# Attention values in block form, softmax sums and weighted values with features on partitions

### Which function is being tuned?

```python
def _attention(x, W_q, W_k, W_v, W_o):          # 16 heads of 16 features, 64 tokens a sequence
    q = split(x @ W_q.T)
    k = split(x @ W_k.T)
    v = split(x @ W_v.T)
    attn = softmax(scale * einsum('bnqd,bnkd->bnqk', q, k), axis=-1)
    o = einsum('bnqk,bnkd->bnqd', attn, v)
    return o.transpose(0, 2, 1, 3).reshape(b, l, dm) @ W_o.T
...
x = x + a_alpha * _attention(_ada_rmsnorm(x, t, attn_gamma_w, attn_beta_w), W_q, W_k, W_v, W_o)
x = x + f_alpha * _swiglu(_ada_rmsnorm(x, t, ffn_gamma_w, ffn_beta_w), gate_w, hidden_w, out_w, out_b)
```

### What does the change do?

- The values are projected per sequence and per half of the heads, two 64-column tiles of the array side by side, so that the result already lies on the partitions of `vB`. ScalarE evicts it there in two instructions of 64 partitions each, after GpSimd's clear of `vB`. The four copies by DMA and the columns of ones are gone.
- The softmax sums come from a product of their own: the fixed matrix `both` (128 x 32, ones in the rows of each head) with the exponentials, in four 32-column strips, into all 128 x 512 elements of `r0`. VectorE inverts them whole.
- The weighing has the values as the stationary operand, in 32-column strips, and gives features on partitions. The transposes and ScalarE's eviction are gone; VectorE's product writes `oT`.
- The selectors that spread the per-sequence vectors over the tokens have 8 copies in place of 4, so 128 rows in place of 64.
- The lists of the engines are otherwise in the same order; `clear_values(0)` stands on GpSimd where it stood.

```diff
-COPIES = 4
+COPIES = 8
...
-        vB = [place(f"vB_{g}", [P, GB, 3, P], F32, attn_at[g] + 6144) for g in range(GROUPS)]
-        vT = [place(f"vT_{g}", [P, PAIRS, D], F32, attn_at[g] + 12288) for g in range(GROUPS)]
-        o_n = place("o_n", [P, PAIRS, D], F32, up_hi_at + 14336)
-        oT = place("oT", [P, HALVES, GT], F32, up_at + 14336)
+        vB = [place(f"vB_{g}", [P, GB, 8, 2, 16], F32, attn_at[g] + 6144) for g in range(GROUPS)]
+        rec = [place(f"rec_{g}", [P, 2 * GT], F32, attn_at[g] + 10240) for g in range(GROUPS)]
+        oT = [place(f"oT_{g}", [P, HALVES, GT], F32, attn_at[g] + 12288) for g in range(GROUPS)]
...
-                def place_v(g):
-
-                    sp.wait_ge(v_taken, g + 1)
-                    sp.wait_ge(zero_ready, (g + 1) * 3)
-                    for bp in range(2):
-                        for hp in range(2):
-                            dst = vB[g][hp * L:(hp + 1) * L].rearrange("p (a e) h n -> p a e h n", e=2)[:, :, bp, hp]
-                            src = vT[g][bp * L:(bp + 1) * L].rearrange("p a (h n) -> p a h n", h=2)[:, :, hp]
-                            sp.dma_start(dst, src).then_inc(v_put[g], 16)
...
                     pool.wait_ge(up_val, GROUPS * UP_CHUNKS * 2)
                     nc.gpsimd.memset(vB[g][:], 0.0).then_inc(zero_ready, 1)
-                    for hp in range(2):
-                        pool.wait_ge(zero_ready, 3 * g + 1 + hp)
-                        at = vB[g][span(hp, L), :, 2].rearrange("p b (t d) -> p b t d", d=16)[:, :, :, hp]
-                        nc.gpsimd.memset(at, 1.0).then_inc(zero_ready, 1)
-                    pool.wait_ge(zero_ready, 3 * g + 3)
...
                 def v_part(g):
 
                     act.wait_ge(proj, (g + 1) * 3)
-                    nc.scalar.activation(vT[g][:].rearrange("p a (h j d) -> p (a h) j d", h=2, j=8),
-                                         q_bank[g][:].rearrange("p (a h d j) -> p (a h) j d", a=PAIRS, h=2, j=8), ACT.Copy).then_inc(v_taken, 1)
+                    act.wait_ge(zero_ready, g + 1)
+                    for hp in range(2):
+                        at = span(hp, L)
+                        nc.scalar.activation(vB[g][at, :, :, hp], q_bank[g][at].rearrange("p (b d j) -> p b j d", b=GB, j=8),
+                                             ACT.Copy).then_inc(v_taken, 1)
...
-                def take_oT(g):
-
-                    act.wait_ge(o_turned, g + 1)
-                    if g:
-                        act.wait_ge(ya_ready, g)
-                    nc.scalar.activation(oT[:].rearrange("p t n -> p (t n)"), r1[:], ACT.Copy).then_inc(oT_ready, 1)
...
-                def normalize(g, pair):
-
-                    n = g * PAIRS + pair
-                    dve.wait_ge(o_ready, n + 1)
-                    if n >= 2:
-                        dve.wait_ge(o_norm, n - 1)
-                    bank = r[pair][:, 0:384].rearrange("p (t n) -> p t n", n=48)
-                    nc.vector.reciprocal(rec[:, pair], bank[:, :, 32:34]).then_inc(o_rec, 1)
-                    dve.wait_ge(o_rec, n + 1)
-                    if g:
-                        dve.wait_ge(o_turned, g)
-                    nc.vector.tensor_tensor(o_n[:, pair].rearrange("p (t h d) -> p t h d", h=2, d=16),
-                                            bank[:, :, 0:32].rearrange("p t (h d) -> p t h d", h=2),
-                                            rec[:, pair].unsqueeze(3).broadcast_to([P, 8, 2, 16]), ALU.mult).then_inc(o_norm, 1)
+                def invert_sums(g):
+
+                    dve.wait_ge(sums_ready, g + 1)
+                    nc.vector.reciprocal(rec[g][:], r0[:]).then_inc(o_rec, 1)
+
+                def normalize(g):
+
+                    dve.wait_ge(o_ready, g + 1)
+                    dve.wait_ge(o_rec, g + 1)
+                    nc.vector.tensor_tensor(oT[g][:].rearrange("p t (a n) -> p a t n", a=PAIRS), r1[:].rearrange("p (a t n) -> p a t n", a=PAIRS, t=HALVES),
+                                            rec[g][:].rearrange("p (a t n) -> p a t n", a=PAIRS, t=HALVES), ALU.mult).then_inc(oT_ready, 1)
...
-                        pe.wait_ge(v_taken, g)
+                        pe.wait_ge(v_taken, 2 * g)
...
                 def project_v(g):
 
                     pe.wait_ge(q_taken, g + 1)
-                    for a in range(PAIRS):
+                    for b in range(GB):
                         for k in range(HALVES):
-                            mm = nc.tensor.matmul(q_bank[g][:, span(a, D)], n_f[g][:, k, span(a, P)], qkvo[:, 2, k], start=(k == 0), stop=(k == HALVES - 1))
+                            for hp in range(2):
+                                mm = nc.tensor.matmul(q_bank[g][span(hp, L), span(b, P)], n_f[g][:, k, span(b, L)], qkvo[:, 2, k, span(hp, P)],
+                                                      start=(k == 0), stop=(k == HALVES - 1), tile_position=(0, hp * L))
                     mm.then_inc(proj, 1)
...
-                def weigh(g, pair):
-
-                    if pair == 0:
-                        pe.wait_ge(sexp, 2 * (g + 1))
-                        pe.wait_ge(v_put[g], 64)
+                def sum_weights(g):
+
+                    pe.wait_ge(sexp, 2 * (g + 1))
                     if g == 0:
-                        if pair == 0:
-                            pe.wait_ge(k_taken, 4)
-                        else:
-                            pe.wait_ge(v_taken, 2)
-                    elif pair == 0:
+                        pe.wait_ge(k_taken, 4)
+                    else:
                         pe.wait_ge(ya_scaled, 1)
-                    else:
+                    for s in range(4):
+                        mm = nc.tensor.matmul(r0[32 * s:32 * s + 32, :], both, pr[g][:, span(s, 512)], start=True, stop=True, tile_position=(0, 32 * s))
+                    mm.then_inc(sums_ready, 1)
+
+                def weigh(g):
+
+                    pe.wait_ge(v_taken, 2 * GROUPS)
+                    if g:
                         pe.wait_ge(oT_ready, 1)
                     p_ = pr[g][:].rearrange("p (s i n) -> p s i n", s=4, i=4)
-                    for t in range(HALVES):
-                        for s in range(4):
-                            for e in range(2):
-                                at = (t * 4 + s) * 48
-                                mm = nc.tensor.matmul(r[pair][e * L:(e + 1) * L, at:at + 48], p_[:, s, pair * 2 + t, e * L:(e + 1) * L],
-                                                      vB[g][:, pair * 2 + e, :, span(t * 4 + s, 16)], start=True, stop=True)
+                    for i in range(4):
+                        for e in range(2):
+                            for s in range(4):
+                                mm = nc.tensor.matmul(r1[32 * s:32 * s + 32, i * P + e * L:i * P + (e + 1) * L],
+                                                      vB[g][:, i // 2 * 2 + e, i % 2 * 4 + s].rearrange("p h d -> p (h d)"),
+                                                      p_[:, s, i, span(e, L)], start=True, stop=True, tile_position=(0, 32 * s))
                     mm.then_inc(o_ready, 1)
-
-                def turn_o(g):
-
-                    for i in range(PAIRS):
-                        pe.wait_ge(o_norm, g * PAIRS + PAIRS)
-                        for t in range(HALVES):
-                            mm = nc.tensor.transpose(r1[:, t * GT + i * P:t * GT + (i + 1) * P], o_n[:, i, span(t, P)], ident)
-                    mm.then_inc(o_turned, 1)
 
                 def output(g):
 
                     pe.wait_ge(oT_ready, g + 1)
                     for i in range(PAIRS):
                         for k in range(HALVES):
-                            mm = nc.tensor.matmul(r0[:, span(i, D)], oT[:, k, span(i, P)], qkvo[:, 3, k], start=(k == 0), stop=(k == HALVES - 1))
+                            mm = nc.tensor.matmul(r0[:, span(i, D)], oT[g][:, k, span(i, P)], qkvo[:, 3, k], start=(k == 0), stop=(k == HALVES - 1))
...
-                weigh(0,0)
-                weigh(0,1)
+                sum_weights(0)
+                weigh(0)
...
-                turn_o(0)
...
-                weigh(1,0)
-                weigh(1,1)
+                sum_weights(1)
+                weigh(1)
                 gate_value(0,0)
-                turn_o(1)
```

More of the change, by code:

```diff
@@ L124, in build @@
         sm = sb("small_sb", [P, SMALL])
-        ident, parity = sm[:, IDENT:IDENT + P], sm[:, PARITY:PARITY + 2]
+        ident, parity, both = sm[:, IDENT:IDENT + P], sm[:, PARITY:PARITY + 2], sm[:, BOTH:BOTH + 32]
         bd, condT = sm[:, BD:BD + 1], sm[:, CONDT:CONDT + NB]
@@ L197, in build @@
         mT = sb("mT", [P, P])
-        rec = sb("rec", [P, PAIRS, 8, 2])
         l_stats, l_mv = sb("l_stats", [P, TILES, 6]), sb("l_mv", [P, TILES, 2])
@@ L233, in build @@
         zero_ready, proj, q_taken, k_taken, v_taken = (sem(n) for n in ("a_zero", "a_proj", "a_q_taken", "a_k_taken", "a_v_taken"))
-        v_put = by_group("a_v_put")
```

(18 more changed lines are left out.)

### What did one profiled run look like?

How to read it: one execution, slowest core, us unless ns; L and a number is a source line. 1 busy time by engine, 2 the same in 40 slices (tenths; PEclk the granted TensorE clock), 3 DMA queues, 4 the chain that set the end, 5 groups by cost and what they waited for, 6 DMA issues and landing times.

```text
span 152.7 us, 3244 instructions; the slowest of 8 cores (147.3 to 152.7 us)
## 1 busy us (share of the span) xinstructions
PE 138.2 (90%) x1247; PEld 106.8 (70%) x1247; DVE 91.8 (60%) x228; ACT 81.0 (53%) x163; POOL 27.2 (18%) x28
## 2 busy tenths in 40 slices
PE   7379998999999999999399998998999999999950
PEld 7359685667666568669294666974797799988830
DVE  0088656898985466610024657296446449998973
ACT  3169448746388967666405667655443442430610
POOL 1200031000000000794003220399530000000000
PEclk9955999999999999999959999999999999999998
DMA  3974599999562989989972895999998139200011
GB/s 74 248 270 116 137 308 356 345 324 350 176 249 71 294 260 242 314 192 303 268 245 58 303 368 92 291 409 352 303 318 230 27 68 217 38 0 4 0 69 69
DMA packets 12407, 31.89 MB, mean 209 GB/s; under 512 B 1380, under 2 KB 7400, under 8 KB 9960
## 3 DMA queue, kind: packets, MB, share of 16 engines
q1 hardware_dynamic: 11960, 30.64, 65.5%
q10 hardware_dynamic: 432, 1.05, 2.6%
HBM read 28.54 MB, written 2.62 MB: 204 GB/s over the span
## 4 chain that ended last, share of the span: by engine, by line
PE 66%; DMA 17%; DVE 5%; SPq 4%; issue 3%; ACT 3%; DVEq 0%
PE score L1324 11%; DMA up_raw<-in_upT 10%; PE score L1326 9%; PE score L1325 9%; PE gen_bank L1427 9%; DMA gin<-in_genW 7%; PE r L1460 5%; PE score L1454 2%; PE r L1550 2%; PE r L1484 2%; PE r L1440 2%; PE r L1370 2%; SPq L331 2%; PE r L1636 2%; DVE up_lo L864 2%
## 5 line engine op out<-in xcount | busy, mean ns | idle before, releaser
L621 ACT ACTIVATE gout<-gen_bank 128x512 f32<-128x512 f32 x16 | 9.5, 595 | 17.4 <-PE gen_bank L1427 17.3
L1324 PE MATMUL score<-n_hi,ff_hi 128*128 128x256 f32 x64 | 18.6, 291 | 0.0
L1325 PE MATMUL score<-n_lo,ff_hi 128*128 128x256 f32 x64 | 17.9, 280 | 0.0
L1326 PE MATMUL score<-n_hi,ff_lo 128*128 128x256 f32 x64 | 17.9, 280 | 0.0
L1427 PE MATMUL gen_bank<-gin,gen_cond 128*32 128x512 f32 x128 | 17.0, 604 | 0.9 <-DMA gin<-in_genW 0.7
L435 POOL TENSOR_TENSOR ff_lo<-ff_raw,ff_hi 128x1024 fp32r<-128x1024 f32 x4 | 9.6, 2418 | 44.4 <-ACT ff_hi L502 44.4
L1324 PE MATMUL score<-up_hi,n_hi 128*128 128x512 f32 x32 | 13.8, 433 | 0.7 <-DVE up_lo L864 0.7
L1324 PEld LDWEIGHTS score<-n_hi,ff_hi 128*128 128x128 f32 x64 | 12.0, 188 | 2.6 <-issue 1.7
L1092 DVE TENSOR_TENSOR f_lo<-f_h,f_hi 128x256 fp32r<-128x256 f32 x16 | 10.1, 642 | 5.5 <-ACT f_hi L678 5.5
L1325 PE MATMUL score<-up_lo,n_hi 128*128 128x512 f32 x32 | 12.8, 400 | 0.0
L1326 PE MATMUL score<-up_hi,n_lo 128*128 128x512 f32 x32 | 12.6, 393 | 0.0
(11 more groups left out here) (188 smaller groups left out, 314.8 us busy)
## 6 DMA issues: line engine op xcount, KB each, us to landing
gin<-in_genW SPq DMA_DIRECT2D x16, 1024.0 KB, 8.4
ff_raw<-in_ffT SPq DMA_DIRECT2D x4, 512.0 KB, 11.8
generated<-gout SPq DMA_DIRECT2D x32, 64.0 KB, 4.3
up_raw<-in_upT SPq DMA_DIRECT2D x3, 512.0 KB, 8.2
down_raw<-in_downT SPq DMA_DIRECT2D x1, 1024.0 KB, 12.7
qkvo<-in_qkvoT SPq DMA_DIRECT2D x1, 1024.0 KB, 14.1
out_raw<-in_outT SPq DMA_DIRECT2D x1, 1024.0 KB, 20.3
wd<-generated SPq DMA_DIRECT2D x2, 512.0 KB, 8.2
```

What stands on the lines that cost most here:

```text
L621: nc.scalar.activation(gout[:, f % 2, t % FLUSH], gen_bank[:], ACT.Copy).then_inc(gen_taken, 1)
L1324: nc.tensor.matmul(out_, w_hi, a_hi, start=start, stop=False, skip_group_check=quiet)
L1325: nc.tensor.matmul(out_, w_hi, a_lo, start=False, stop=False, skip_group_check=quiet)
L1326: return nc.tensor.matmul(out_, w_lo, a_hi, start=False, stop=stop, skip_group_check=quiet)
```

### How long did it take before?

| | |
|---|---|
| time, median of 3 | 153.29 us (152.9 to 153.59) |
| span of the profiled execution, core 2, the slowest | 152.7 us |
| spans of cores 0 to 7 | 151.2, 147.7, 152.7, 149.0, 152.6, 147.3, 148.0, 150.8 us |
| mean granted clock of cores 2 and 4 | 0.962, 0.966 |
| busy on core 2: PE, DVE, ACT, POOL | 138.2 (90%), 91.8 (60%), 81.0 (53%), 27.2 us (18%) |
| PE busy between 66 and 76 us: cores 2, 4 | 7.67, 10.00 us |
| PE busy between 84 and 120 us: cores 2, 4 | 34.81, 32.97 us |
| core 2 between 76.2 and 80 us: granted clock | 0.55 |
| PE, one tile of generation: four strips of 512 columns | 1.06 us (17.0 us over 16) |
| PE, 48 score matmuls in strips, group 1, at 80.76 us | 0.99 us |
| chain that ended last: PE, DMA | 66%, 17% of the span |

### What happened to the run time?

Change in run time: +1.6%.

The changed kernel took 156.4 us, median of four executions (155.87 to 160.26), against 153.44 us (152.9 to 155.13) for the kernel before beside it on the same chip: 1.0162 of its time, 95% interval 1.0104 to 1.0221. It is slower, by 1.6%. Its profiled execution took 155.87 us, with a longest span of 154.1 us on core 2.

What follows compares the result with a forecast made beforehand. TensorE was taken to bound the stretch; clear, weighing, reciprocals and clock summed to about +2 us on core 2, and core 4's terms to about +2.3, giving 155.0 us, range 152.6 to 157.2, slower by over 0.5% with 0.7.

Steps and rivals of the forecast that it cites:

- The wait for the clear: Group 0's values: ScalarE's eviction waits for GpSimd's clear, begun only at 66.83 us, so the turned scores start 2.8 us later.
- The low clock: Behind the new gap before the turned scores on TensorE: the granted clock may fall, costing 1.5 us more on core 2.
- The forecast's second sum: Core 4: +2.8 clear, +0.6 weighing, -0.6 transposes, +1 reciprocals, less 1.5 absorbed by gaps for weight tiles: about +2.3 us.
- The gain at the weighing: First weighing on TensorE: strips 1.3 us, sums 1.1 us; core 2 gains up to 3.3 us, core 4 nothing.
- The reciprocal: VectorE, 512 elements, twice, 3.3 to 4.2 us: delays group 0's maxima and the third gate, +1 to +1.5 us on core 2.
- The waits for weight tiles: Core 4: gaps in which TensorE waits for weight tiles absorb an estimated 1.5 us of the delay.
- the sum of the slowest core: Core 2: +2.8 clear, -3.3 weighing, +1 to +1.5 reciprocals, +1.5 clock: about +2 us.
- The rival: Reciprocal at one element a cycle, clock up through the gap; removed copy wait and transposes win: 151.5 us; faster given 0.18.

### Why was the prediction right on the direction, and where its sum was off?

The forecast was 155.0 us, slower by more than 0.5%, with ScalarE's new wait for GpSimd's clear as the main cause. The kernel took 1.0162 of the time before (1.0104 to 1.0221), and the main cause was that wait: ScalarE's eviction of the values stood 2.87 us for GpSimd's clear, which stood behind two subtractions in GpSimd's list; TensorE then stood still for 2.07 us for the maxima that ScalarE evicts next, and on five of eight cores it ran at half clock behind that. With only the clear moved ahead of GpSimd's two subtractions the kernel took 151.02 us, 0.973 of the kernel before (0.9645 to 0.9816), and the stretch with the wait, from ScalarE's eviction of generated tile 4 to that of tile 6, took 12.9 to 13.0 us where it had taken 15.1 on three cores and 18.3 to 18.4 on five. That is 2.1 and 5.4 us for this one wait. Point by point:

- **The wait for the clear: right, over-sized.** The forecast was 2.8 us later for the turned scores; TensorE's wait was 2.05 to 2.07 us on every core. The step that failed was to put the whole delay of ScalarE's eviction of the maxima on TensorE. Before the change this eviction ended at 66.50 us and TensorE used it only at 67.11, behind a generated tile. 0.6 us of the delay was slack.
- **The low clock: right in kind, half its size.** The forecast took 1.5 us from the weighing of group 0, 3.62 us at half clock against 2.07 us. Measured by stretches between the same two evictions, cores that fell took 18.3 to 18.4 us and cores that did not 15.1: 3.2 us. The forecast's second sum, for a core whose copied values had come in time, had no term for the clock at all, and core 7, such a core before, fell as well. The low clock lasted from 69 to 76 us on the slowest core (granted 0.65 and 0.52 in two windows of 3.6 and 4.5 us), and all of it fell on dense work. The old low stretch was 3.8 us, and the price was taken from the one group of matmuls in it. With the wait kept but filled with nine useless products the clock stayed at 1.00 on all cores and the ratio was 0.9959 instead of 1.0162, 3.1 us less.
- **The gain at the weighing: durations right, counted too widely.** The forecast took 3.3 us off the slowest core there. The rows that it cites give 3.8 (a late start of 2.55 and 3.62 us at low clock, less 1.3 and 1.1), and 0.3 where it put 0.6 on a core without the late start; it does not say what the rest is. The strips took 1.10 us (1.3 estimated) and the sums 1.07 us (1.1 estimated), and the late start behind the copied values is gone. On cores without that late start the two together are no gain, 2.17 us against 2.07. In the profile before only core 2 had the full loss: 16.7 us in the same stretch, where the other seven took 12.5 to 14.0. With the clear first every core took 12.9 to 13.0. So the gain is 3.7 us on one core and 0.8 us in the mean of the eight.
- **The reciprocal: duration right, effect over-sized.** It took 3.36 us for 512 elements (3.3 to 4.2 forecast), and the third gate waited 0.8 us for VectorE (about 1 forecast). But with a plain copy of 0.69 us in its place the ratio was 1.0148, against 1.0162: TensorE's next tile then waited 1.1 us for an eviction instead. The forecast gave it 1 to 1.5 us; about 0.4 us is what the stretches show, and the time is known too roughly to check it. The failed step: a wait that ends was counted as won without asking which wait comes next.
- **The selectors: missed.** They were in the diff and in no term of the sum. The kernel before with 128-row selectors alone took 151.3 us, 0.9764 of its time (0.9669 to 0.9859), and with 64 rows put back in the changed kernel the ratio rose from 1.0162 to 1.0293. The traces put 2.0 us on it, on every core, in a stretch that the forecast took to be untouched.
- **The waits for weight tiles: not tested.** The forecast let such waits absorb an estimated 1.5 us on core 4. Before, the time from the eviction of tile 11 to that of tile 15 was 18.4 us on that core and 15.8 to 16.5 on the others; in the changed kernel it was 15.8 on all eight. That speaks for it, but no run was made for it.

So the number came out near in part by luck. The forecast had the low clock 1.7 us too small; it left out a gain of 2.0 us and had the wait and the reciprocals together 1.3 to 1.8 us too large. These alone would have made it 1.6 to 2.1 us too high, and it was too low: 1.7 us above the kernel before were forecast, 2.5 us (0.0162 of 153.4) were measured. What turns it is most likely the gain at the weighing, 3.3 us in the sum of the slowest core against 0.8 us in the mean of the cores. Which core set the time in the executions without a profile is not known in this detail, so the sum is closed no further.

The rival, in which the clock stays up and the reciprocal runs like a copy, named two conditions, and both were false: five of eight cores fell to half clock, and the reciprocal took 3.36 us where the copy took 0.69. With both made true, the clear first and a copy for the reciprocal, four executions took 150.27, 151.22, 154.99 and 155.37 us, too scattered to judge its 151.5. The Trainium skill, page VectorE: DVE Perf Modes, under its walkthrough of the 8-slice pipeline, describes the reciprocal as an iterative divide with a repeat count of 8. The trace agrees that it is several times slower than a copy; 3.36 us for 512 elements is 6.6 ns per element, startup included.

What the new attention form is worth without the wait is not settled. With the clear first the whole change stood at 0.973 (0.9645 to 0.9816), and the selectors alone at 0.9764 (0.9669 to 0.9859); the intervals overlap. What the traces do show is that the stretch of group 0's weighing took 12.9 to 13.0 us on all cores with the clear first, where the kernel before took 12.5 us on a core whose copied values came in time and 16.7 us on one where they did not. The form does not win on the best core. It makes all cores alike.

### What carries over to other kernels?

When a copy or a load is replaced by a direct write, look up who clears or frees the target, when that engine gets to it, and what stands behind the new waiter in its own list: here it was enough to put the clear ahead of two subtractions in GpSimd's list, so that it ran in idle time at 43 us instead of at 66. Price a gap on TensorE at its own length and again at what the low clock may take from the dense work behind it, here 0, 1.6, 3.2 or 4.9 us after a wait of 2.1, and where the gap can't be closed, try filling it. Read every line of a diff for the shapes of its matmuls: the one-character edit that gave the small products as many rows as their neighbours took 2.0 us out of every core, which nothing else in this change did.

### What was not expected of the hardware?

- Products of 64 rows between products of 128 rows, all of 512 columns: 0.43 us from start to next start against 0.23, and 0.34 against 0.23 for the successor; over the stretch with eight of them 2.0 us.
- A wait of 2.07 us brought TensorE from 2.4 to 1.2 GHz on five cores (granted clock 1.00 ahead of it, 0.50 to 0.65 behind it) and left it at 2.4 on three, in one execution. In two other kernels with the same wait five of eight cores fell as well, and the cost on a core was 1.6, 3.2 or 4.9 us. Filled with products it brought no fall on any core, also in one execution.
- The reciprocal of 512 fp32 elements on VectorE took 3358 ns and a copy of the same elements 691 ns.
